# A recurrent scan without the extra bf16 product of each step

## The diff under test

The helper, its constant and its one call in each of the 128 steps are left out. Everything else stays in its order.

```diff
-        FILL = 384
...
-            def keep_clock_up():
-
-
-                nc.tensor.matmul(ps[:, C, 2 * B:2 * B + FILL], select[:, 0, :], select[:, 0:FILL // P, :], start=False,
-                                 stop=True, skip_group_check=True)
-
...
                         if s == 0:
                             tanh_of_x(block, 0)
-                        keep_clock_up()
                         pe.wait_ge(xr_ready, turn)
                         nc.tensor.matmul(ps[:, C, s % 2 * B:(s % 2 + 1) * B], wh[:, 2, :], xr[:], start=False, stop=True,
                                          skip_group_check=True).then_inc(c_done, 1)
```

## The program it belongs to

```python
def step(h, i):
    x = jnp.take(h_e, i, axis=1)
    row = jnp.take(norm_adjT, i, axis=1)
    x_par = jnp.einsum('bj,bjd->bd', row, h)
    iou = x @ W_ioux.T + b_ioux + x_par @ W_iouh.T + b_iouh
    r, z = jnp.split(iou, 2, axis=1)
    r, z = (jax.nn.sigmoid(r), jax.nn.sigmoid(z))
    hc = jnp.tanh(x @ W_coux.T + b_coux + x_par * r @ W_couh.T + b_couh)
    h_new = z * x_par + (1.0 - z) * hc
    h = jax.lax.dynamic_update_slice(h, h_new[:, None, :], (0, i, 0))
    return (h, None)
h_out, _ = jax.lax.scan(step, h_e, jnp.arange(n))
```

## Baseline

| | before |
|---|---|
| time, median of 3 runs | 1592.58 us (1592.53 to 1593.31) |
| the profiled execution: time, span | 1591.89 us, 1590.1 us |
| TensorE busy (products), share of the span | 1278.0 us, 80% |
| VectorE busy | 1011.1 us, 64% |
| mean granted clock, whole span | 0.776 |
| mean granted clock, 1055 to 1190 us (about the first span of the scan) | 0.68 |
| 1190 to 1319 us (the second) | 0.64 |
| 1319 to 1447 us (the third) | 0.66 |
| 1447 to 1590 us (the fourth) | 0.63 |
| products of the line that is left out (L1526) | 128, 57.2 us busy |

### Its profile

One profiled execution on the slowest core, in us unless ns is written; L12 is line 12 of the kernel. 1 busy time (PEld: TensorE's weight loads), 2 busy tenths in 40 slices (PEclk: granted clock), 3 DMA queues, 4 the chain that ended last, 5 costly groups with the idle time before them and its releaser, 6 DMA issues. The chain is left out here.

```text
span 1590.1 us, 22641 instructions
## 1 busy us (share of the span) xinstructions
PE 1278.0 (80%) x6295; PEld 958.1 (60%) x6295; DVE 1011.1 (64%) x2933; ACT 548.1 (34%) x1228; POOL 569.1 (36%) x849
## 2 busy tenths in 40 slices
PE   7499999999999997899935551478878878887984
PEld 4356566656566563699934441367656756765863
DVE  3366666676767676116258875466777776777667
ACT  3144443444444442122214444732232232222221
POOL 1124233333333332001025655524434444443444
PEclk9799999999999998555667775566866666667575
DMA  1100001010101001100010000630030011003001
GB/s 69 68 11 30 20 20 40 0 40 0 40 0 40 0 0 39 34 8 0 0 65 27 26 0 0 243 89 8 15 87 7 7 29 65 13 7 87 7 7 40
DMA packets 23050, 51.07 MB, mean 32 GB/s; under 512 B 4253, under 2 KB 6621, under 8 KB 22373
## 3 DMA queue, kind: packets, MB, share of 16 engines
q1 hardware_dynamic: 20399, 49.50, 10.4%
q10 hardware_dynamic: 2592, 0.97, 0.2%
HBM read 27.29 MB, written 8.85 MB: 23 GB/s over the span
## 5 line engine op out<-in xcount | busy, mean ns | idle before, releaser
L226 POOL TENSOR_TENSOR zh<-z,h 128x512 f32<-128x512 f32 x64 | 96.3, 1504 | 271.2 <-ACT z L197 271.2
L307 DVE SCALAR_TENSOR_TENSOR n_pre<-ps,b_hh,r 128x512 f32<-128x512 f32 x80 | 60.1, 751 | 140.6 <-ACT r L195 140.6
L317 DVE TENSOR_TENSOR n<-n,z 128x512 f32<-128x512 f32 x80 | 112.4, 1405 | 21.2 <-ACT n L199 21.2
L396 PE MATMUL ps<-edges,m_sb 128*128 128x128 f32 x640 | 87.3, 280 | 35.9 <-ACT m_sb L191 20.3
L396 PEld LDWEIGHTS ps<-edges,m_sb 128*128 128x128 f32 x640 | 81.2, 193 | 55.7 <-DVE edges L300 25.6
L1348 POOL TENSOR_TENSOR zx<-z,x_par 128x64 f32<-128x64 f32 x128 | 41.8, 326 | 162.5 <-ACT z L1301 161.7
L195 ACT ACTIVATE r<-ps,b_rz 128x512 f32<-128x512 f32 x80 | 55.0, 687 | 123.5 <-PE ps L412 123.5
L1299 ACT ACTIVATE r<-ps,bias 128x64 f32<-128x64 f32 x128 | 40.2, 314 | 154.2 <-PE ps L1586 142.7
L193 ACT COPY agg_sb<-ps 128x512 f32<-128x512 f32 x80 | 46.9, 586 | 134.5 <-PE ps L396 134.5
L368 PEld LDWEIGHTS ps<-h,w_hh 128*128 128x128 f32 x256 | 48.9, 191 | 61.7 <-issue 61.7
L1593 PE MATMUL ps<-x_par,wh 128*128 128x64 f32 x256 | 72.3, 378 | 16.9 <-DVE x_par L1412 16.8
(11 more groups left out here) (224 smaller groups left out, 3338.8 us busy)
## 6 DMA issues: line engine op xcount, KB each, us to landing
h_in<-in_x_fm SPq DMA_DIRECT2D x16, 256.0 KB, 2.6
adj<-in_adj_nm SPq DMA_DIRECT2D x8, 512.0 KB
X<-in_x_nm SPq DMA_DIRECT2D x8, 512.0 KB, 4.1
x_in<-X SPq DMA_DIRECT2D x16, 256.0 KB, 2.4
staged<-X SPq DMA_DIRECT2D x8, 512.0 KB, 2.9
x_kept_scratch<-X SPq DMA_DIRECT2D x8, 512.0 KB, 3.7
inverse_fm<-inverse_by_node SPq DMA_DIRECT2D x4, 1024.0 KB, 9.8
result<-x_kept_scratch SPq DMA_DIRECT2D x16, 256.0 KB, 3.7
```

The lines of the kernel that those rows point to most:

```text
L226: nc.gpsimd.tensor_tensor(zh[:, s, :], z[:, s, :], src[:, s, :], ALU.mult).then_inc(zh_ready, 1)
L307: nc.vector.scalar_tensor_tensor(out=n_pre[:, s, :], in0=ps[:, HN[s], :], scalar=b_hh[:, 2:3], in1=r[:, s, :], op0=ALU.add, op1=ALU.mult). ...
L317: nc.vector.tensor_tensor(n[:, s, :], n[:, s, :], z1[:, s, :], ALU.mult).then_inc(n_scaled, 1)
L396: one = nc.tensor.matmul(ps[:, SHARED[1 - s], g * P:(g + 1) * P], m_sb[:, s, g * P:(g + 1) * P], edges[:, s, g * P:(g + 1) * P], start=Tru ...
```

## A guess before measuring

Each scan step was taken as a loop through TensorE, ScalarE and VectorE, its length hanging on TensorE's clock. A clock loss of 11 us less a direct gain of 6 made it 5 us slower: 1597.5 us, between 1586 and 1610.

## Timing with the edit

The edit hardly moved the run time (+0.34%).

| | before | without the product |
|---|---|---|
| time, median of 9 runs each | 1593.19 us (1589.92 to 1593.99) | 1598.08 us (1595.76 to 1601.46) |
| ratio to before | | 1.0034, 95% interval 1.0025 to 1.0042 |
| the profiled execution: time, span | 1591.89 us, 1590.1 us | 1595.84 us, 1594.1 us |

The account below looks back on a forecast made before the run.

Parts of the forecast that it names:

- the clock would fall sooner: In the scan, TensorE does less without the product, so 2.4 GHz ends sooner after bursts; a third of fast steps lost.
- the direct gain: In scan steps at the low clock, the product with xr starts 0.25 us earlier in one of five; about 6 us.
- the bursts lift the clock without the product: Between blocks of the scan, the full bursts stay and the clock still rises in them; no separate size given.
- The loss by the clock: In the scan, a third of the steps at 2.4 GHz go, costing 11 us; all of them would cost 32 us.
- the third I assumed: Assumed share of the scan's fast steps that fall to 1.2 GHz without the product, costing 11 us.
- the 38 steps that I counted as fast: About 30% of the scan's 128 steps, taken to run at 2.4 GHz from the mean clock of 0.63 to 0.68.
- the 0.85 us: Most that a scan step was said to depend on the clock: 2.29 us at 1.00 against 3.14 at 0.50.
- The sum: Whole kernel: 11 us lost by the clock less 6 us gained directly, 5 us slower.
- the way to the other side: In the scan, bursts alone set rise and fall, only 6 us gained, 1586.5 us; faster by over 0.2% had chance 0.28.

## Review

### Why the prediction was right in its outcome, and wrong in two of its terms

**The main cause.** Without the extra bf16 product TensorE's clock falls back to 1.2 GHz sooner after the burst of work between two blocks (a block is 8 steps, and a span of 32 steps has four). Most of the loss lies in the third block of each span, in which every step has a further product to place (it spreads changes of earlier blocks). The four third blocks had 19 us at 2.4 GHz in place of 50, and went from 87.7 to 92.5 us, 4.8 of the 6.5 us by which the scan grew in the traces; the whole kernel went from 1593.19 to 1598.08 us, ratio 1.0034 (1.0025 to 1.0042). With the product put back into the first four steps of each block, those behind the burst, the kernel took 1593.63 us; with it in the last four steps alone, 1598.36 us; with it in every step but over 32 columns, 1599.59 us. So it is the work in the steps behind the burst that brings the time back, and not the presence of an instruction. Ahead of a burst the product shortened the stretches from block to block (89.8 us against 93.4 without any), but the third blocks then took 94.9 us against 92.5, and nothing of it was left in the time.

**That the clock would fall sooner, and that this would outweigh the direct gain: right.** Its mean over the scan fell from 0.65 to 0.59, from some 160 to some 96 us at 2.4 GHz. In the third block of the third span without the product the clock was 1.00 from 1387 to 1393 us, a stretch in which TensorE waited 0.46 us for x_par and 0.29 us for xr, and 0.50 from 1394 to 1409 us. The Trainium skill (TensorE: Matmul & The Clock Gate, "HAM oscillation — how this bites in real kernels") describes a matmul kernel in which the wait for a DMA between two groups of products sends the clock back to its lower level each time. This trace agrees as far as the direction goes: the clock falls in steps in which TensorE waits, though for VectorE and for shorter times.

**That the bursts lift the clock without the product: right.** Without it the clock rose again by the first steps of the third blocks, which ran at 0.57 to 0.65 on the mean. With the product in the last four steps, ahead of the bursts, the mean clock of the scan was 0.61 against 0.59 without it, and the time was the same.

**The direct gain, said to be 6 us: wrong, about 0.8 us.** I read one step in which the product with xr started 0.25 us after xr could have allowed it, and spread that over all steps. Two things were wrong with this. The weights of the waiting product had been loaded under the extra one, so it took 0.53 us there and 0.69 us without it; from the end of xr to the tanh the step won 0.10 us, not 0.25. And it is not one step in five: at 1.2 GHz the fifth step of a first block went from 3.71 to 3.62 us, that of a third block from 3.70 to 3.62, and the sixth of a second block from 3.52 to 3.48; other steps that ran at 1.2 GHz in both kernels did not change (3.30 and 3.30, 3.49 and 3.49). That is at most 0.21 us a span (0.09, 0.08 and 0.04), 0.8 us in all. The stretches from block to block are not taken apart here.

**The loss by the clock, said to be 11 us: too large, about 6 to 7 us,** the 4.9 us by which the medians differ, or the 6.5 us by which the scan grew in the traces, plus the 0.8 us won. The time at 2.4 GHz shrank by more than the third I assumed, by 40% (64 of 160 us), or 15 of the 38 steps that I counted as fast; so a lost one cost 0.4 to 0.5 us and not 0.85. I took the 0.85 us from two rows that were different steps: the first of a fourth block at 2.4 GHz (2.29 us) and one with more work at 1.2 GHz (3.14 us). What the same step loses differs much from step to step: in the third blocks the third and fourth took 2.83 and 2.97 us at the high clock and 3.08 and 3.49 us where it fell, 0.25 and 0.52 us more; the seventh took 2.20 us at 2.4 GHz and 3.06 at 1.2, 0.86 us more. So 0.85 us is near the most that a step was seen to lose, and I took it as the mean. Outside the third blocks little was lost: the first and fourth blocks had some 16 and 8 us less at 2.4 GHz (from the length and the granted clock of their windows) and grew by 0.6 and 0.2 us; the second blocks had no less and changed by -0.3 us. Only the first three steps of these blocks were ever at 2.4 GHz, so what their later ones would lose is not shown. Nor is it shown why the early ones hardly care.

**The sum** of 5 us slower thus met the measured 4.9 us by luck: both terms were too large, the direct gain by 5 us and the loss by 4 to 5.

**That only the 6 us would be gained, 1586.5 us, the way to the other side: it fell.** It asked for an unchanged clock and a direct gain of 6 us; the clock's mean fell from 0.65 to 0.59, and the direct gain was about 0.8 us.

### What to carry to other kernels

An instruction without effect on the output can pay through the clock of its engine: before it is removed, compare the granted clock by stretch, and price the clock with the same step at both levels, not with two different ones, and with several steps, as here they lost between 0.25 and 0.86 us. Here half of the 128 products, those in the steps behind the bursts, did as much as all of them, and most of what they were worth lay in one block of four. A late start of a matmul is not the same as a late end: look at what its weight load did in the meantime, and measure up to the instruction that waits for it.

### What was not expected of the hardware

The clock stayed at 1.2 GHz in steps in which TensorE shows no pause at all. In the second block of the fourth span of the kernel before, TensorE is busy for 12.75 of 12.75 us at a granted clock of 0.50:

```profile
1496.75:1509.50 12.75, 12.75 (x56) 11.31 (x56) 10.42 (x39) 3.45 (x11) 7.04 (x17) 0.50 0.00 1
```

Busy time is modelled from the starts of instructions, so what the chip saw there stays open.

With the same instructions, the same block of different spans got different clocks: with the product of 32 columns, the third blocks ran at 0.63, 0.56, 0.80 and 0.56, and took between 21.91 and 23.73 us. What decided it in each span was not tried.
